# Three expert blocks multiplied ahead of the last tile's values, later weights asked for behind the last transpose

**Profiler page.** How to read it: one execution, slowest core, us unless ns; L and a number is a source line. 1 busy time by engine, 2 the same in 40 slices (tenths; PEclk the granted TensorE clock), 3 DMA queues, 4 the chain that set the end, 5 groups by cost and what they waited for, 6 DMA issues and landing times.

```text
span 1802.0 us, 33037 instructions
## 1 busy us (share of the span) xinstructions
PE 1767.0 (98%) x8614; PEld 820.4 (46%) x8614; DVE 1173.9 (65%) x3161; ACT 724.2 (40%) x1406; POOL 253.8 (14%) x285
## 2 busy tenths in 40 slices
PE   8999999999999999999999999999999999899996
PEld 3444444444444444444444444444444444344553
DVE  6888766666666666666666766666666666363542
ACT  4444444444444434434444343333333344123432
POOL 2000000101000000000011000000000000145565
PEclk9999999999999999999999999999999999999998
DMA  6455456677777777667676687777777778999997
GB/s 211 164 187 187 158 133 149 152 169 167 165 163 167 167 163 167 158 162 166 155 164 145 166 192 179 182 170 173 171 178 177 169 182 256 213 230 256 192 165 100
DMA packets 479308, 313.95 MB, mean 174 GB/s; under 512 B 366481, under 2 KB 382865, under 8 KB 479250
## 3 DMA queue, kind: packets, MB, share of 16 engines
q1 hardware_dynamic: 441650, 249.76, 58.0%
q0 software_dynamic: 16864, 38.35, 10.8%
q10 hardware_dynamic: 20736, 25.18, 4.8%
HBM read 151.10 MB, written 76.37 MB: 126 GB/s over the span
## 4 chain that ended last, share of the span: by engine, by line
PE 91%; DMA 3%; issue 3%; DVE 1%; POOL 1%; ACT 1%; SPq 0%; POOLq 0%; DVEq 0%; ACTq 0%
PE ps L1557 18%; PE ps L1559 18%; PE ps L1558 18%; PE ps L1670 11%; PE ps L1671 11%; PE ps L1672 11%; DMA work<-work 1%; DMA out<-val_region,tok_ids 1%; PE ps L1744 1%; PE ps L1614 1%; DMA work<-q_scratch 0%; DMA turned_rows<-work 0%; DVE work L1173 0%; PE ps L1680 0%; POOL out L723 0%
## 5 line engine op out<-in xcount | busy, mean ns | idle before, releaser
L1557 PE MATMUL ps<-key_region,work 128*128 128x512 f16 (+1 forms) x1220 | 462.4, 379 | 0.5 <-DMA work<-q_scratch 0.5
L1558 PE MATMUL ps<-key_region,work 128*128 128x512 f16 (+1 forms) x1220 | 462.4, 379 | 0.0
L1559 PE MATMUL ps<-key_region,work 128*128 128x512 f16 (+1 forms) x1220 | 462.4, 379 | 0.0
L1670 PE MATMUL ps<-val_region,work 128*128 128x512 f16 x1024 | 388.6, 379 | 12.1 <-DMA work<-work 10.2
L865 ACT ACTIVATE work<-work 128x512 f32<-128x512 f32 x256 | 161.3, 630 | 567.0 <-DVE work L1173 566.5
L1671 PE MATMUL ps<-val_region,work 128*128 128x512 f16 x1024 | 388.7, 380 | 0.0
L1672 PE MATMUL ps<-val_region,work 128*128 128x512 f16 x1024 | 388.5, 379 | 0.0
L1173 DVE SCALAR_TENSOR_TENSOR work<-ps,r_cur,work 128x512 f32<-128x512 f32 x256 | 191.8, 749 | 151.2 <-PE ps L1559 137.2
L1195 DVE TENSOR_TENSOR work<-work 128x512 f16<-128x512 f32 x256 | 176.4, 690 | 75.9 <-ACT work L878 75.8
L873 ACT ACTIVATE work<-work,exp_bias 128x512 f32<-128x512 f32 x256 | 181.4, 709 | 72.0 <-DVE exp_bias L1191 55.4
L1183 DVE CUSTOM_DVE_ANT_0 work<-work 128x512 f32<-128x512 f32 x256 | 177.3, 693 | 49.5 <-DVE work L1180 47.7
(11 more groups left out here) (208 smaller groups left out, 1673.7 us busy)
## 6 DMA issues: line engine op xcount, KB each, us to landing
work<-in_adj SPq DMA_DIRECT2D x256, 256.0 KB, 3.0
turned_rows<-work SPq DMA_DIRECT2D x33, 256.0 KB
work<-in_valueT SPq DMA_DIRECT2D x8, 1024.0 KB, 6.7
work<-in_x SPq DMA_DIRECT2D x8, 1024.0 KB, 5.3
work<-in_keyT SPq DMA_DIRECT2D x8, 1024.0 KB, 5.4
q_scratch<-work SPq DMA_DIRECT2D x8, 1024.0 KB, 5.1
work<-q_scratch SPq DMA_DIRECT2D x32, 256.0 KB, 2.8
work<-in_x SPq DMA_DIRECT2D x32, 256.0 KB, 3.1
```

Source lines behind the costliest of these rows:

```text
L1557: nc.tensor.matmul(bank, st[0], mv[0], start=(k == 0), stop=False)
L1558: nc.tensor.matmul(bank, st[0], mv[1], start=False, stop=False)
L1559: last = nc.tensor.matmul(bank, st[1], mv[0], start=False, stop=(k == n - 1))
L1670: nc.tensor.matmul(bank, st[0], mv[0], start=first, stop=False)
```

**Old kernel.**

| | us |
|---|---|
| median of 3 runs | 1798.28 (1797.74 to 1801.68) |
| span of the profiled execution | 1802.0; of its own time no other figure is given |
| TensorE (PE) busy | 1767.0 (98%) |
| VectorE busy | 1173.9 (65%) |
| ScalarE busy | 724.2 (40%) |
| GpSimd busy | 253.8 (14%) |
| PE busy from 1500 to 1530 / to 1560 | 28.16 of 30 / 21.65 of 30 |
| granted TensorE clock from 1530 to 1560 | 0.89 of full speed |
| share of the chain of waits: PE / DMA / issue | 91% / 3% / 3% |

**Computes.**

```python
def gnn(query, key, value, adj):                       # N = 4096, D = 512
    q, k, v = query @ Wq.T + bq, key @ Wk.T + bk, value @ Wv.T + bv
    s = (q @ k.T) / N ** 0.5 * adj
    s = where(abs(s) < 1e-5, -1e9, s)
    return softmax(s) @ v @ Wm.T + bm

def ffn(x):                                            # 8 experts, the best 2 of each row
    gate = softmax(x @ Wg + bg); vals, idx = top_k(gate, 2)
    w = (one_hot(idx) * vals).sum(...) / vals.sum()
    y = einsum('si,eoi->seo', x, We) + be
    return einsum('seo,se->so', y, w)

x = x + gnn(layernorm(x), key, value, adj)
x = x + ffn(layernorm(x))
```

**Patch.** Three things are done. The first three blocks are multiplied in `attend_last`, behind the next-to-last tile's values and ahead of the last tile's; their rows are asked for before the last tile's transposes instead of between them, and the results stay in PSUM until the last tile is done. The loads of experts three to seven (two pieces of 512 KB each, on ScalarE's queue) are asked for once the last transpose has landed, instead of right behind the last tile's scores. The eight loads of the biases (256 KB each) are asked for together, behind the last transposes and the rows of block three, and have a semaphore of their own.

```diff
--- before.py
+++ after.py
@@ -55,6 +55,7 @@
     BLOCKS = (2 * NH + E * (P - 1)) // P
     SEQ = HALVES * BLOCKS
     LEAD, PAIRS = 33, 6
+    EARLY = 3
     AT_ONCE = 3
     OF_HALF = [0] * LEAD + [1] * LEAD + [0, 1] * PAIRS
     AHEAD = 2
@@ -355,6 +356,7 @@
         piece_stored = sem("piece_stored")
         we_loaded = [sem(f"we_loaded{e}") for e in range(E)]
         we_ready = sem("we_ready")
+        be_loaded = sem("be_loaded")
         pads_ready = sem("pads_ready")
         ystats_done = sem("ystats_done")
         ymom_done = sem("ymom_done")
@@ -620,11 +622,17 @@
                     sp.dma_start(row[:, 0:D].bitcast(F16), tok_dram[st.at]).then_inc(tok_loaded[st.b16], 16)
                     sp.dma_start(row[:, D:ROW], slots[0][bass.ds(at, P), D:ROW]).then_inc(tok_loaded[st.b16], 16)
 
-            def load_bias(e):
-
-                sp.wait_ge(exp_done, (T - 1) * C + e + 1)
-                sp.wait_ge(p_hi, (T - 1) * C + e + 1)
-                sp.dma_start(be_all[:, e, :], be[e:e + 1, :].to_broadcast([P, D])).then_inc(we_loaded[e], 16)
+            def load_biases():
+
+                sp.wait_ge(exp_done, T * C)
+                sp.wait_ge(p_hi, T * C)
+                for e in range(E):
+                    sp.dma_start(be_all[:, e, :], be[e:e + 1, :].to_broadcast([P, D])).then_inc(be_loaded, 16)
+
+            def expert_ready(e):
+
+                sp.wait_ge(we_loaded[e], 32)
+                sp.sem_inc(we_ready, 1)
 
             sp.wait_ge(padded[0], 16 * E)
             for b in range(RING):
@@ -632,30 +640,24 @@
             sp.wait_ge(slotted, 32 * TH)
             sp.wait_ge(s_read, T * C)
             sp.wait_ge(tables_done, 1)
+            sp.wait_ge(rows_kept, 16 * TURNED)
+            for st in lead[:EARLY]:
+                load_block(st)
             for c in range(5):
                 turn_probs(T - 1, c)
-                load_bias(c)
-                if 0 < c < 4:
-                    if c == 1:
-                        sp.wait_ge(rows_kept, 16 * TURNED)
-                    load_block(lead[c - 1])
+                if c < EARLY:
+                    expert_ready(c)
                 if c == 3:
                     residual_io(T - 2, 1)
             for c in range(5, C):
                 turn_probs(T - 1, c)
-                load_bias(c)
             turn_rows(T - 2)
-
-            def expert_ready(e):
-
-                sp.wait_ge(we_loaded[e], 48)
-                sp.sem_inc(we_ready, 1)
 
             sp.wait_ge(bias_done, T)
             sp.wait_ge(s_mm, T * C)
             sp.wait_ge(p_lo, T * C)
             load_block(lead[3])
-            expert_ready(0)
+            load_biases()
             sp.wait_ge(pv_mm, T * C)
             load_block(lead[4])
             load_block(lead[5])
@@ -663,12 +665,10 @@
             sp.dma_start(out_tiles[1][TH - 1], x1_out).then_inc(x1_stored, 16)
             for st in lead[6:9]:
                 load_block(st)
-            expert_ready(1)
             sp.wait_ge(gate_mm, T - 1)
             turn_rows(T - 1)
             for st in lead[9:13]:
                 load_block(st)
-            expert_ready(2)
             for st in lead[13:16]:
                 load_block(st)
             expert_ready(3)
@@ -953,9 +953,6 @@
                 if routes and not last:
                     gap_exponent(t - 2)
                 absolute(t, 7)
-                if last:
-                    for e in range(3, E):
-                        load_expert(e)
                 if splits:
                     piece_high(t - 2, 3)
 
@@ -999,6 +996,8 @@
 
             def block_gate(st):
                 act.wait_ge(y_biased, st.count())
+                if not st.first:
+                    act.wait_ge(pv_mm, T * C)
                 if st.has(RING):
                     act.wait_ge(y_added[st.b8], st.added(RING))
                 nc.scalar.activation(y_out[:, st.b8, :], y_tmp[:, st.b2, :], ACT.Copy,
@@ -1006,6 +1005,8 @@
 
             for b in range(PTR):
                 act.wait_ge(pT_loaded[b], 16 * 2 * T)
+            for e in range(3, E):
+                load_expert(e)
             for st in lead[:AHEAD]:
                 block_hi(st)
             for st in lead:
@@ -1518,6 +1519,7 @@
                 block_lo(st.ahead())
                 if st.first == 0:
                     route_rows(T - 1)
+                    dve.wait_ge(be_loaded, 16 * E)
                 block_bias(st)
                 if st.first == 0:
                     route_low(T - 1, 1)
@@ -1731,8 +1733,10 @@
                         gate_logits(t - 2)
                     if c == 6:
                         ranks(t - 2)
-
-            attend_last()
+                pe.wait_ge(tables_done, 1)
+                pe.wait_ge(s_read, T * C)
+                for st in lead[:EARLY]:
+                    multiply_block(st)
 
             def turn_block(st):
                 if not st.h:
@@ -1759,24 +1763,20 @@
                 product(y_bank(st.bank), [((rows[:, 0, k, :], rows[:, 1, k, :]),
                                          (we[:, e, k, 0], we[:, e, k, 1])) for k in range(KC)]).then_inc(y_mm, 1)
 
+            attend_last()
             for c in range(C):
                 times_values(T - 1, c)
-                if c == 6:
-                    for st in lead[:AHEAD]:
-                        turn_block(st)
-            pe.wait_ge(tables_done, 1)
-            for st in lead:
+            gate_logits(T - 2)
+            for st in lead[EARLY:]:
                 turn_block(st.ahead())
                 if st.first == 3:
                     pe.wait_ge(x1_done, T)
                 multiply_block(st)
-                if st.first == 0:
-                    gate_logits(T - 2)
-                if st.first == 4:
+                if st.first == 6:
                     ranks(T - 2)
-                if st.first == 7:
+                if st.first == 9:
                     gate_logits(T - 1)
-                if st.first == 11:
+                if st.first == 13:
                     ranks(T - 1)
             pe.wait_ge(tables_done, 2)
             for st in rest:
```

**Effect.** New time over old: 1.0030, so close to no change.

The changed kernel takes 1805.01 us (median of 6, 1803.11 to 1806.45) where the kernel before takes 1799.26 us (1797.74 to 1801.68) on the same chip: a ratio of 1.0030, 95% interval 1.0020 to 1.0039. It is slower by 5.75 us.

What follows compares the result with a forecast made beforehand. TensorE was taken to bound this stretch, through to the end. Of 11.9 us gained 11 were counted, less about 4.3 lost: net 6.7 us faster, 1791.5 us, range 1786 to 1798.

Steps and rivals of the forecast that it cites:

- The gain: TensorE's holes in the last two tiles' values and half clock: 8.8 + 1.7 + 1.4 = 11.9 us gained, 11 counted.
- the cost of the loads' new place: Behind the last tile's values: biases and five experts, about 7 MB, travel as blocks four and five ask for rows; 2 us added.
- The loss: After the last tile's values: waits of blocks three and four, 1.2 and 1.1 us, plus 2 us for loads; about 4.3 us.
- the cover: Behind the last tile's values: without the moved blocks, block three waits 1.2 us for the residual, block four 1.1 for bias addition.
- The way to slower: Moved loads hold up rows or biases: two 8.8 us holes with half clock, some 20 us lost, 1806 us; slower 0.11.

**Why the prediction was wrong.**

It said 1791.5 us, faster by 6.7 us; it came out 5.75 us slower.

**The main cause.** The eight biases (256 KB each) were asked for behind the last transposes, at the same time as ten expert pieces of 512 KB, and this crowd of loads held block four, the fifth block, in two ways. The last bias landed 16.66 us after it was asked for, at 1576.99; the changed kernel's first bias addition waits for all eight, a block's product stays in one of four PSUM banks until its bias is added, and block four takes block nought's bank. And block four's own rows, asked for behind the biases on the same queue, were complete only at 1577.8, 15.7 us after they were asked for. TensorE stood idle for 13.32 us, until 1579.00, and then did 12 multiplications at half clock. With the biases alone put back to their old places the rows took 7.5 us, the hole was 2.34 us and the ratio to the kernel before went from 1.0030 to 0.9986, some 8 us. With the experts' weights put back and the biases left late, the eight biases took a median of 4.5 us in place of 13.0 and the hole was 2.48 us. So neither load alone makes a hole of that size; the two together do. A separate wait for each bias was not tried: the first one had landed 8.0 us after it was asked for, at 1564.5, but the rows would still have held block four until 1577.8.

**The gain was right.** Forecast: 11.9 us, of which 11 were counted. A second profile of the kernel before shows 8.11 us ahead of chunk 6 of the next-to-last tile, 1.59 us in the last tile, 0.46 us among the blocks (not in the forecast), and nine multiplications in 3.63 us behind the first hole where 1.94 would do: 11.9 us together. All of that is gone in the changed kernel. With the late experts alone the kernel was faster, 0.9975 of the time before (0.9963 to 0.9987), and the hole ahead of chunk 6 was gone; with the experts alone put back to their old place it was there again, 6.86 us. So the reason given (the transposes shared the DMA engines with the experts' weights) is shown.

**The step that failed** is the cost of the loads' new place. The prediction saw that the biases and five experts, about 7 MB, would travel just when blocks four and five ask for their rows, and added 2 us for it. The first bias addition was taken to end 4.9 us behind the last tile's values, as in the kernel before; it ended about 18 us behind them (1578.75 against 1560.8). Block three, forecast to wait 1.2 us for the last tile's residual, waited 1.77 us, but for its own gates, which landed at 1562.6; the residual had ended at 1561.9. The loss was 1.77 + 13.32 us of holes and 5.06 - 2.59 = 2.5 us of half clock, 17.6 us in place of 4.3. Against 11.9 us gained that is 5.7 us; the first transposes of the late blocks came 5.4 us later in the changed kernel (1651.70 against 1646.30), and the medians differ by 5.75.

**The sum that would have shown it** is bytes by rate. The prediction had the 7 MB, and the busiest slices of this stretch in the kernel before moved 408 GB/s: an estimate of 17 us or more from these two. The changed kernel moves 7.2 MB in the 19 us behind the last tile's values, at 380 GB/s. What was asked for in the midst of that landed near its end, the last bias at 1576.99 and block four's rows at 1577.8. That a second queue does not keep loads apart is stated by the Trainium skill in "DMA: Bandwidth & Descriptors", section "Issuing engines are not separate DMA queues": transfers started by the scalar, sync or gpsimd engine run on the same 16 DMA engines and interleave. The traces agree: biases on SyncE's queue (SP) took 13.0 us (median) beside experts' weights on ScalarE's, and 4.5 us without them.

**The moved blocks took the cover away.** The prediction said this and priced it at 1.2 and 1.1 us, with the first bias addition where the kernel before has it. With the loads late, three blocks at their old place made the ratio 0.9992 (0.9981 to 1.0004) in place of 1.0030: they keep TensorE at work while the biases travel, and the loads that wait for the last tile's values start earlier. With biases early, moving the blocks brought nothing that these runs can tell: 0.9986 (0.9971 to 1.0000) with the blocks moved, 0.9975 (0.9963 to 0.9987) without.

**The way to slower was named, at 1806 us**, as two holes of 8.8 us, the moved loads holding up the rows or the biases, and slower had a chance of 0.11. That mechanism is what happened, and it held up both; that its time is close to the 1805.01 measured is in part luck, for there was one hole of 13.32 us and not two of 8.8. The sum of bytes by rate speaks for a larger chance.

**The rows stay slow without the late biases, though less so.** With the biases early, block four still waited 2.34 us, for rows that landed 0.2 us before it started, and block six 2.16 us, also for rows: VectorE waited for the same load until 0.2 us before TensorE started. With the experts asked for later still, behind the gate of block two, rows asked for ahead of them landed in 2.4 us (one landing in the trace) and block four was not held, but the rows asked for beside the experts took a median of 15.8 us and the time was 1.0012 of that before (1.0002 to 1.0022). Whether some order of these loads keeps all 11.9 us was not tried.

**What to carry to other kernels.**

A load that is moved out of one crowd makes another where it lands: add up the bytes asked for in the new stretch, divide by the rate, and take that as the time at which the last of it lands, before the gain is counted. Work that only seems to stand behind a stage may be the cover for the first loads of the next stage; look at what the next instruction waits for before it is moved ahead. When a change has parts, cost each by itself: here one part gave 4.4 us (1800.20 to 1795.79), and the whole lost 5.75.

**What the runs showed of the hardware.**

The granted clock is lost by short holes too, though not by every one. With the biases put back to their old places, TensorE started again at 1563.34 us after 1.87 us idle, at full clock at first, and from 1564.60 us multiplications were 0.43 us apart in place of 0.22: the granted clock from 1564.60 to 1567.10 was 0.50 of full speed, 1.2 GHz and no longer 2.4. After 1.59 us idle in the kernel before and 1.77 in the changed one, none were. The length of the hole alone does not decide it: with the biases put back, 2.34 us idle ahead of block four were followed by half clock, and 2.16 us ahead of block six were not (1.00 from 1579.40 to 1582.00). The Trainium skill, "TensorE: Matmul & The Clock Gate", section "What's actually happening", has it that "the default state is throttled, and activity releases the throttle"; the multiplications behind the hole of 13.32 us agree with that, at a granted clock of 0.50 from 1579.00 to 1583.90 and 1.00 from 1584.10 on.
